# Cross-attention with a routed feed-forward layer on eight cores: new orders on every engine, score products of 64 rows in pairs

## The chip, the cores and the metric

The kernel runs on the eight cores of one Trainium2 chip, with one and the same program on each. A core has five engines that run side by side, each through its own list of instructions in order: TensorE (PE in the profile; PEld are its weight loads), VectorE (DVE), ScalarE (ACT), GpSimd (POOL) and SyncE (SP), which here issues the transfers. They wait for each other by semaphores. The metric is device time in microseconds (us) of the slowest of the eight cores.

## What is computed

Each core takes two of the sixteen batches (x: 128 rows of 256; ctx: 128 rows of 64) through one layer; weights are the same on every core:

```python
x = x + xattn(layernorm(x), ctx, ctx, Wc, bc)
x = x + ffn(layernorm(x), w_router, w_gate, w_up, w_down, amplitudes, ...)

# xattn: 16 heads of 16 in 4 groups; a group shares its keys, which are the values too
scores = einsum('bghsd,bgtd->bghst', qh, kh) * scale
out = einsum('bghst,bgtd->bghsd', softmax(scores), vh)      # then out @ Wc.T + bc

# ffn: 8 bases of 128, mixed by the 4 best of 128 experts, and a shared part of 256
topk_p, topk_idx = top_k(softmax(xt @ w_router), 4)
basis = silu((xt @ w_gate).reshape(T, 8, 128)) * (xt @ w_up).reshape(T, 8, 128)
out = einsum(mix[topk_idx], basis) @ w_down weighted by topk_p / sum(topk_p) * expert_scale
out = out + (silu(xt @ shared_w_gate) * (xt @ shared_w_up)) @ shared_w_down
```

## The kernel before

The orders are written out by hand: each engine has its own block of small functions, and below them the list of calls that is the engine's program. All waits are explicit. `n` is the batch (0 or 1), `h` one of two halves of the heads, `p` one of two pairs of groups, `c` one of two halves of the 256 columns of the model.

**Loads.** SP issues all of them at the start, in one order that the change leaves alone: x[0], ctx, Wc, x[1], bias, the four pieces of w_gate and w_up (512 KB each), router, shared weights, amplitudes and expert_scale, down weights.

**Precise products.** Large products are made from two rounded parts: a weight piece `w_all` is rounded to `w_hi` (`weight_hi`), and `w_lo` is what is left (`weight_lo`); y is split into `yT_hi` and `yT_lo` in the same way. `wide` then makes three products of 128x512 per column half: hi by hi, hi by lo, lo by hi. Piece 0 of w_hi is made on ACT, pieces 1 and 2 on POOL, 3 and 4 on ACT; w_lo of 0 to 3 on POOL and of 4 on DVE.

**Attention.** DVE and ACT write the parts of q (`q_parts`) and k (`k_parts`); PE transposes them (`transpose_q`, `transpose_k`), ACT or DVE carries them from the banks to `qT` and `kT`. `max_scores` makes the scores once only for their row maxima (`maxima`, DVE), which are written into a column of `q_parts`; a second transposition (`transpose_q_max`, carried out as `q_maxT` by ACT) takes them into the products of `scores`, and ACT makes the exponentials (`exps`). In each unit of scores (n, h, p) two groups lie in 128 rows, with zeros in `k_parts` so that a product of 128 rows by 256 columns gives both. `values` makes four products of 32 columns side by side, `transpose_values` and `transpose_attn` bring them into rows and back, DVE divides (`reciprocal`, `divide`). `add_bias` prepares `xcb`, the residual with the bias; `seed_y` puts it into the bank of y and `project` adds the projection. `y_full` carries y to SBUF, `y_hi` and `y_lo` split it, in one piece of 256 columns.

**Feed-forward.** Every gate, up and shared product waits for `y_lo` of its batch. `transpose_x1`, the second statistics, `rsqrt2` (POOL), `route`, and the choice of four on DVE (`best_logits`, `keep_four`, `mark_four`, `choose`) run beside the wide products; `transpose_chosen` and `mix_experts` give the coefficients that `basis` (DVE) needs. `keep_four` copies four numbers of `top8` into `best4`. `square_amplitudes` starts the mixing table from amplitudes and expert_scale. At the end POOL and PE add up the bases, and `down_shared` and `down_mixed` make the output.

## Time and profile before

| | |
|---|---|
| time of the runs, slowest core | 57.71 us median of 3 (57.23 to 58.66) |
| span of the profiled execution (core 1, the slowest of 8) | 55.9 us |
| span of the other cores | 52.9 to 55.7 us |
| busy of the span | PE 79%, PEld 62%, DVE 68%, ACT 51%, POOL 50% |
| shares of the chain that ended last | PE 37%, SP's issues 19%, DVE 19%, a transfer 14% |

The time of a run is that of the span and of what lies around it (launch, end), which the trace of the program does not hold. A row of a timeline gives the start in us from the beginning of the span, the length in us, the engine, the line of the program, the operation, what it writes and reads, and in brackets how long the engine had stood idle and for whom. Equal instructions that follow each other stand in one row ("x4").

### The profile page before, as it was taken

To read this page: it belongs to the slowest core of one execution; us is meant where nothing else is said; L and a number is where in the kernel's file an instruction comes from. 1 tells how busy PE (TensorE), PEld (TensorE's weight loads), DVE (VectorE), ACT (ScalarE), POOL (GpSimd) and SP (SyncE) were. 2 spreads that over 40 slices of the span, in tenths; PEclk is the share of its full clock that TensorE was granted. 3 is DMA by queue.
4 is the path that set the end of the run, shared out by engine and by line. 5 is a ranking of instruction groups with operands and counts; after the bars stand their busy time and mean duration, and the time that the engine had idled before them with its cause. 6 is when DMAs were issued, how large, how long until landed. Compare 5 with 4: busy or idle time off the path is not lost.

```text
span 55.9 us, 961 instructions; the slowest of 8 cores (52.9 to 55.9 us)
## 1 busy us (share of the span) xinstructions
PE 43.9 (79%) x273; PEld 34.7 (62%) x273; DVE 38.2 (68%) x131; ACT 28.8 (51%) x66; POOL 27.8 (50%) x35
## 2 busy tenths in 40 slices
PE   4995995830999980549999999449999999989900
PEld 3762882620894930349848898238887887879600
DVE  3974799984072399996027899899599988565020
ACT  4607673039966773319589962368531540861100
POOL 4034494325999999920000299944000196887000
PEclk9999999999855999995579999999999999999999
DMA  0586889889987300000000000000000000000211
GB/s 0 138 153 173 166 150 182 198 327 394 341 205 233 122 9 0 0 0 0 0 0 6 0 0 0 0 0 0 12 0 0 0 0 0 0 0 0 94 40 53
DMA packets 3876, 4.19 MB, mean 75 GB/s; under 512 B 800, under 2 KB 2848, under 8 KB 3872
## 3 DMA queue, kind: packets, MB, share of 16 engines
q1 hardware_dynamic: 3872, 4.14, 27.5%
q8 instruction: 2, 0.03, 0.2%
q14 instruction: 2, 0.02, 0.1%
HBM read 3.88 MB, written 0.26 MB: 74 GB/s over the span
## 4 chain that ended last, share of the span: by engine, by line
PE 37%; SPq 19%; DVE 19%; DMA 14%; issue 4%; ACT 1%; DVEq 0%; ACTq 0%
PE bank L819 19%; DMA escale<-in_L_ffn_expert_scale 14%; SPq L306 7%; DVE best L1122 4%; SPq L308 4%; DVE amp_sq L1193 3%; DVE xcb L1047 3%; PE bank L785 3%; PE bank L895 3%; PE bank L754 2%; SPq L309 2%; DVE w_lo L1040 2%; PE bank L735 2%; PE bank L900 2%; SPq L312 1%
## 5 line engine op out<-in xcount | busy, mean ns | idle before, releaser
L368 POOL TENSOR_TENSOR w_lo<-w_all,w_hi 128x1024 fp32r<-128x1024 f32 x4 | 10.3, 2566 | 1.9 <-ACT w_hi L540 1.7
L819 PE MATMUL bank<-w_hi,yT_hi 128*128 128x512 f32 (+1 forms) x22 | 9.1, 413 | 0.0
L1055 DVE TENSOR_REDUCE q_parts<-bank 128x4 fp32r<-128x512 f32 x8 | 5.4, 685 | 4.5 <-PE bank L706 4.5
L819 PE MATMUL bank<-w_hi,yT_lo 128*128 128x512 f32 (+1 forms) x22 | 8.2, 374 | 0.0
L819 PE MATMUL bank<-w_lo,yT_hi 128*128 128x512 f32 (+1 forms) x22 | 8.2, 374 | 0.0
L394 POOL TENSOR_TENSOR rstd<-var,neg_half 128x2 f32<-128x2 f32 x2 | 1.5, 754 | 9.1 <-DVE var L1104 9.1
L735 PE MATMUL bank<-q_maxT,kT 128*128 128x256 f32 x16 | 3.9, 366 | 2.2 <-ACT q_maxT L499 2.2
L1168 DVE SCALAR_TENSOR_TENSOR bases<-bank,coeff,gated 128x128 f32<-128x128 f32 x16 | 4.7, 344 | 0.8 <-PE bank L819 0.8
L735 PEld LDWEIGHTS bank<-q_maxT,kT 128*128 128x128 f32 x16 | 2.8, 234 | 3.6 <-ACT q_maxT L499 2.4
L540 ACT ACTIVATE w_hi<-w_all 128x1024 fp32r<-128x1024 f32 x3 | 3.2, 1055 | 3.2 <-DMA w_all<-in_L_ffn_w_gate 3.2
L819 PEld LDWEIGHTS bank<-w_hi,yT_lo 128*128 128x128 f32 x22 | 4.1, 188 | 0.8
L505 ACT ACTIVATE probs<-bank 128x512 f32<-128x512 f32 x7 | 4.1, 603 | 1.0 <-PE bank L735 0.9
L657 PE MATMUL bank<-const-bfloat16-1.0 128*128 128x256 bf16 x18 | 4.0, 415 | 0.8 <-PEq L1355 0.8
L819 PEld LDWEIGHTS bank<-w_hi,yT_hi 128*128 128x128 f32 x22 | 4.2, 192 | 0.5
L819 PEld LDWEIGHTS bank<-w_lo,yT_hi 128*128 128x128 f32 x22 | 4.2, 190 | 0.5
L720 PE MATMUL bank<-ident_r,q_parts 128*128 128x128 f32 x16 | 2.3, 273 | 2.5 <-DVE q_parts L1055 2.5
L706 PE MATMUL bank<-kT,qT 128*128 128x256 f32 x16 | 4.0, 342 | 0.0
L399 POOL TENSOR_TENSOR sum<-bases 128x512 f32<-128x512 f32 x1 | 1.3, 1294 | 5.5 <-DVE bases L1168 5.5
L570 ACT ACTIVATE tanh_g<-bank,rstd 128x512 f32<-128x512 f32 x4 | 2.7, 684 | 2.5 <-PE bank L819 2.4
L363 POOL TENSOR_TENSOR w_hi<-w_all,const-float32-1.0 128x1024 fp32r<-128x1024 f32 x2 | 3.8, 1896 | 0.0
L720 PEld LDWEIGHTS bank<-ident_r,q_parts 128*128 128x128 f32 x16 | 1.8, 154 | 3.0 <-DVE q_parts L1055 3.0
L657 PEld LDWEIGHTS bank<-const-bfloat16-1.0 128*128 128x128 bf16 x18 | 2.5, 142 | 1.8 <-issue 0.7
(140 smaller groups left out, 110.9 us busy)
## 6 DMA issues: line engine op xcount, KB each, us to landing
w_all<-in_L_ffn_w_gate SPq DMA_DIRECT2D x2, 512.0 KB, 10.0
w_all<-in_L_ffn_w_up SPq DMA_DIRECT2D x2, 512.0 KB, 11.3
rows<-in_x SPq DMA_DIRECT2D x2, 128.0 KB, 3.0
wc_sb<-in_L_xattn_Wc SPq DMA_DIRECT2D x1, 256.0 KB, 3.6
w_all<-in_L_ffn_shared_w_gate SPq DMA_DIRECT2D x1, 256.0 KB, 7.0
w_all<-in_L_ffn_shared_w_up SPq DMA_DIRECT2D x1, 256.0 KB, 9.1
down_sb<-in_L_ffn_shared_w_down SPq DMA_DIRECT2D x1, 256.0 KB, 7.0
out<-out_sb SPq DMA_DIRECT2D x2, 128.0 KB, 2.0
```

Of the source, the lines that this page charges most:

```text
L306: sp.dma_start(piece(w_all, i), src.rearrange("(c p) n -> p c n", p=P)[:, :, half * W:(half + 1) * W]).then_inc(w_loaded[i], 16)
L363: nc.gpsimd.tensor_tensor(piece(w_hi, i), piece(w_all, i), nc.const_aps.tensor(1.0, [P, KC, W], F32), ALU.mult).then_inc(w_hi_done[i], 1)
L368: nc.gpsimd.tensor_tensor(piece(w_lo, i), piece(w_all, i), f32(piece(w_hi, i)), ALU.subtract).then_inc(w_lo_done[i], 1)
L505: nc.scalar.activation(probs[n][v][:, :, :].rearrange("t x s -> t (x s)"), ps_score[v % 2][:, :], ACT.Exp, scale=SCORE_SCALE).then_inc(pro ...
L540: nc.scalar.activation(piece(w_hi, i), piece(w_all, i), ACT.Copy).then_inc(w_hi_done[i], 1)
L657: nc.tensor.matmul(dst[:, 0:W // 2], ones[:, 0:P], ones[:, 0:W // 2], start=True, stop=True)
L706: t = nc.tensor.matmul(ps_max[p][:, 2 * T * j:2 * T * (j + 1)], qT[n][:, h, 2 * p + j, :], kT[:, n, p, :, :].rearrange("r a t -> r (a t)") ...
L720: t = nc.tensor.transpose(ps_qmax[:, (2 * p + j) * S:(2 * p + j + 1) * S].bitcast(F32R), q_block(n, h, p, j), ident_r[:, :])
L735: t = nc.tensor.matmul(ps_score[p][:, 2 * S * a:2 * S * (a + 1)], kT[:, n, p, a, :], q_maxT[n][:, h, 2 * p:2 * p + 2, :].rearrange("r j s ...
L819: t = nc.tensor.matmul(ffn_bank(n, what, half)[:, 0:width], l[n][:, c, :], r[:, c, col:col + width], start=(c == 0 and i == 0), stop=(c == ...
L1055: nc.vector.tensor_reduce(places[:, p, :, :, 3 * DH], ps_max[p][:, :].rearrange("s (j a t) -> s j a t", a=2, t=T), AX.X, ALU.max).then_inc ...
L1168: nc.vector.scalar_tensor_tensor(out=bases[n][:, k, :], in0=src, scalar=coeff[n][:, k:k + 1], in1=gated[half][n][:, i * I:(i + 1) * I], op ...
```

## The change

1. **Score products of 64 rows.** `k_parts` and `kT` lose their zeros and half their size. `max_scores(n, h)` and `scores(n, h)` now make both pairs of groups at once: each product takes 64 of the 128 rows, and two such products, in the upper and the lower 64 rows, write to two different banks. `max_scores` makes eight products of 128 columns, `scores` four of 256. `transpose_k` has two transpositions instead of four.
2. **Idle products.** 22 products of ones instead of 18 at the start, and `bridge` and `bridge_late`, 14 more between the first products of attention.
3. **y by halves.** `y_hi` and `y_lo` work on 128 columns each, and a wide product waits for the half that it reads; `y_full(0)` is on DVE.
4. **Other engines.** `weight_hi(0)` goes from ACT to POOL, `weight_hi(2)` from POOL to ACT, the evacuation of the projection `wcT_c` from ACT to DVE, `q_hi(1)` from DVE to ACT.
5. **The best four.** `best_logits` writes straight into `best4`, and `keep_four` overwrites the other four places by a memset; the copy is gone.
6. **The last sum.** POOL's `add_45` and `add_most` go; PE adds the first half and four bases as transpositions (five, where three ordinary products stood).
7. **All orders** are new: `mean_projection` stands behind the first scores, `square_amplitudes` behind `divide(1, 1)`, `add_bias(0)` ahead of the maxima of batch 1, `transpose_chosen(0)` later among the wide products.

The core of the diff:

```diff
-        k_parts = two("k_parts", [P, PAIRS, 3, P], F32R)
+        k_parts = two("k_parts", [P, PAIRS, 2, 4 * DH], F32R)
-        kT = sb("kT", [P, B, PAIRS, 2, T], F32R)
+        kT = sb("kT", [P, B, PAIRS, T], F32R)
...
+            def bridge(count):
+                for _ in range(count):
+                    nc.tensor.matmul(ps_w[:, D:2 * D], ones[:, 0:P], ones[:, 0:W // 2], start=True, stop=True)
+
+            def bridge_late(count):
+                pe.wait_ge(wbar_done, 1)
+                bridge(count)
...
-            def max_scores(n, v):
-                h, p = divmod(v, PAIRS)
+            def max_scores(n, h):
+                pe.wait_ge(qT_done[h][n], 2)
                 pe.wait_ge(kT_done[n], 1)
...
-                for j in range(2):
-                    t = nc.tensor.matmul(ps_max[p][:, 2 * T * j:2 * T * (j + 1)], qT[n][:, h, 2 * p + j, :],
-                                         kT[:, n, p, :, :].rearrange("r a t -> r (a t)"), start=True, stop=True)
-                t.then_inc(max_ps[n], 1)
+                for p in range(PAIRS):
+                    for j in range(2):
+                        for a in range(2):
+                            rows = slice(ROWS * a, ROWS * (a + 1))
+                            t = nc.tensor.matmul(ps_max[a][:, (2 * p + j) * T:(2 * p + j + 1) * T],
+                                                 qT[n][rows, h, 2 * p + j, :], kT[rows, n, p, :], start=True, stop=True)
+                t.then_inc(max_ps[n], 2)
...
-                for a in range(2):
-                    t = nc.tensor.matmul(ps_score[p][:, 2 * S * a:2 * S * (a + 1)], kT[:, n, p, a, :],
-                                         q_maxT[n][:, h, 2 * p:2 * p + 2, :].rearrange("r j s -> r (j s)"),
-                                         start=True, stop=True)
-                t.then_inc(score_ps[n], 1)
+                for p in range(PAIRS):
+                    for a in range(2):
+                        rows = slice(ROWS * a, ROWS * (a + 1))
+                        t = nc.tensor.matmul(ps_score[a][:, 2 * S * p:2 * S * (p + 1)], kT[rows, n, p, :],
+                                             q_maxT[n][rows, h, 2 * p:2 * p + 2, :].rearrange("r j s -> r (j s)"),
+                                             start=True, stop=True)
+                t.then_inc(score_ps[n], 2)
...
-            def y_lo(n):
-                dve.wait_ge(y_done, n + 1)
-                dve.wait_ge(y_hi_done, n + 1)
...
+            def y_lo(n, c):
+                dve.wait_ge(y_hi_done[c], n + 1)
+                dve.wait_ge(y_done[n], 1)
+                nc.vector.tensor_tensor(yT_lo[n][:, c, :], yT[n][:, c, :], f32(yT_hi[n][:, c, :]),
+                                        ALU.subtract).then_inc(y_lo_done[c], 1)
...
-                nc.vector.max(top8[n][:, :], logits[n][:, 0:E]).then_inc(top8_done, 1)
+                nc.vector.max(best4[n][:, :], logits[n][:, 0:E]).then_inc(top8_done, 1)
...
-                nc.vector.tensor_copy(best4[n][:, 0:TOPK], top8[n][:, 0:TOPK]).then_inc(best4_done, 1)
+                nc.vector.memset(best4[n][:, TOPK:8], SPARE).then_inc(best4_done, 1)
...
-            keep_warm(18, bank[3])
+            keep_warm(22, bank[3])
             pe.wait_ge(const_made, 1)
-            mean_projection()
+            transpose_q(0, 0)
             transpose_k(0)
-            transpose_q(0, 0)
+            bridge(2)
             transpose_q(0, 1)
             transpose_k(1)
             max_scores(0, 0)
+            bridge(2)
+            bridge(2)
+            bridge(4)
+            mean_projection()
+            transpose_q_max(0, 0)
             max_scores(0, 1)
...
-            scores(0, 1)
+            bridge_late(4)
```

What this moves, at three places of the programs. First ACT, from the evacuation of the keys (`kT`) to the second `qT` of batch 1; before:

```order
L484 ACTIVATE kT<-bank 128x512 x2
L489 ACTIVATE qT<-bank 128x512
L540 ACTIVATE w_hi<-w_all 128x2x512
L459 ACTIVATE wcT_c<-bank 128x512
L499 ACTIVATE q_maxT<-bank 128x256 x2
L489 ACTIVATE qT<-bank 128x512
```

and now:

```order
L477 ACTIVATE kT<-bank 128x256 x2
L482 ACTIVATE qT<-bank 128x512
L435 ACTIVATE q_parts<-xc,rstd 128x4x2x16 x2
L442 ACTIVATE q_parts<-xc,rstd 128x4x2x16
L452 ACTIVATE wbar<-bank 128x256
L492 ACTIVATE q_maxT<-bank 128x256 x2
```

The rounding of the first weight piece, which needs that piece's transfer, no longer stands ahead of `q_maxT`; four short instructions do.

Then DVE, from the last maxima of batch 0 to y (L1055 and L1070 are `maxima`, `amp_sq` is `square_amplitudes`, `xcb` is `add_bias`); before:

```order
L1055 TENSOR_REDUCE q_parts<-bank 128x2x2 x2
L1222 BN_AGGR bias_mean<-bias_stats 128x2
L1055 TENSOR_REDUCE q_parts<-bank 128x2x2
L1193 TENSOR_TENSOR amp_sq<-amp 128x16
L1060 RECIPROCAL den_rec<-bank 128x8
L1197 TENSOR_REDUCE power<-amp_sq 128x8
L1055 TENSOR_REDUCE q_parts<-bank 128x2x2
L1047 SCALAR_TENSOR_TENSOR xcb<-bias_bc,bias_mean,xc 128x256
L1065 TENSOR_TENSOR attn<-bank,den_rec 128x2x4x16
```

and now, up to the halves of y:

```order
L1070 TENSOR_REDUCE q_parts<-bank 128x2x2 x2
L1007 COPY wcT_c<-bank 128x512
L1075 RECIPROCAL den_rec<-bank 128x8
L1080 TENSOR_TENSOR attn<-bank,den_rec 128x2x4x16
L1070 TENSOR_REDUCE q_parts<-bank 128x2x2 x2
L1075 RECIPROCAL den_rec<-bank 128x8
L1080 TENSOR_TENSOR attn<-bank,den_rec 128x2x4x16
L1062 SCALAR_TENSOR_TENSOR xcb<-bias_bc,bias_mean,xc 128x256
L1001 COPY yT<-bank 128x256
L1075 RECIPROCAL den_rec<-bank 128x8
L1080 TENSOR_TENSOR attn<-bank,den_rec 128x2x4x16
L1103 TENSOR_TENSOR yT_lo<-yT,yT_hi 128x128
```

`amp_sq` is gone from between the maxima, and `xcb` of batch 1 now stands straight ahead of y.

Last POOL, the weight pieces up to `rsqrt2(0)`; before:

```order
L351 TENSOR_TENSOR wc_c<-wc_sb,wbar 128x256 x2
L333 TENSOR_TENSOR rstd<-var_eps,neg_half 128x1
L358 TENSOR_TENSOR q_parts<-q_parts,const-float32-1.0 128x4x2x16 x2
L368 TENSOR_TENSOR w_lo<-w_all,w_hi 128x2x512
L363 TENSOR_TENSOR w_hi<-w_all,const-float32-1.0 128x2x512
L368 TENSOR_TENSOR w_lo<-w_all,w_hi 128x2x512
L363 TENSOR_TENSOR w_hi<-w_all,const-float32-1.0 128x2x512
L368 TENSOR_TENSOR w_lo<-w_all,w_hi 128x2x512
L394 TENSOR_TENSOR rstd<-var,neg_half 128x2
```

and now:

```order
L348 TENSOR_TENSOR wc_c<-wc_sb,wbar 128x256 x2
L340 COPY v_ones<-ctx_sb 128x4x16 x2
L360 TENSOR_TENSOR w_hi<-w_all,const-float32-1.0 128x2x512
L365 TENSOR_TENSOR w_lo<-w_all,w_hi 128x2x512
L360 TENSOR_TENSOR w_hi<-w_all,const-float32-1.0 128x2x512
L365 TENSOR_TENSOR w_lo<-w_all,w_hi 128x2x512 x2
L382 TENSOR_TENSOR rstd<-var,neg_half 128x2
```

The number of long weight instructions is the same; the first is now a rounding that waits for its transfer alone, and the last `w_lo` of the row waits for a rounding on ACT that stands behind `y_hi`.

## Rows read from the trace of the kernel before

**Rows 1.** Spans and granted clock of two cores: the profiled and the fastest
```profile
core 1: 55.9 us, clock 0.939
core 4: 52.9 us, clock 0.968
```
**Rows 2.** The chain of waits that ended last: start, length, what
```profile
11.97 7.84 DMA escale<-in_L_ffn_expert_scale
...
19.84 1.91 DVE amp_sq L1193
...
22.55 1.89 DVE xcb L1047
...
39.49 3.61 PE bank L819 x15
...
53.08 0.42 DVE out_sb L1188
```
**Rows 3.** Timeline, 8.5 to 14 us: first maxima, their transposition, ACT up to q_maxT
```profile
8.58 1.27 DVE L1055 TENSOR_REDUCE q_parts<-bank 128x4 fp32r<-128x512 f32 x2
...
9.90 0.53 PE L720 MATMUL bank<-ident_r,q_parts 128*128 128x128 f32 x4 [0.75 <-DVE q_parts L1055]
...
12.06 1.06 ACT L540 ACTIVATE w_hi<-w_all 128x1024 fp32r<-128x1024 f32 x1 [3.18 <-DMA w_all<-in_L_ffn_w_gate]
...
13.50 0.65 ACT L499 ACTIVATE q_maxT<-bank 128x256 fp32r<-128x256 f32 x2
```
**Rows 4.** Timeline, 19 to 26 us: DVE and POOL
```profile
19.34 0.47 PE L706 MATMUL bank<-kT,qT 128*128 128x256 f32 x2
...
19.82 1.90 POOL L363 TENSOR_TENSOR w_hi<-w_all,const-float32-1.0 128x1024 fp32r<-128x1024 f32 x1
...
21.80 2.35 POOL L368 TENSOR_TENSOR w_lo<-w_all,w_hi 128x1024 fp32r<-128x1024 f32 x1
21.87 0.68 DVE L1055 TENSOR_REDUCE q_parts<-bank 128x4 fp32r<-128x512 f32 x1
22.47 1.96 DVE L1047 SCALAR_TENSOR_TENSOR xcb<-bias_bc,bias_mean,xc 128x256 f32<-128x256 f32 x1
...
25.05 0.47 DVE L1047 SCALAR_TENSOR_TENSOR xcb<-bias_bc,bias_mean,xc 128x256 f32<-128x256 f32 x1
```
**Rows 5.** Timeline, 29 to 50 us: first wide product, the choice of four, waits of PE
```profile
29.87 0.48 PE L819 MATMUL bank<-w_hi,yT_hi 128*128 128x512 f32 x1
...
32.59 3.17 POOL L368 TENSOR_TENSOR w_lo<-w_all,w_hi 128x1024 fp32r<-128x1024 f32 x1
...
33.76 2.03 DVE L1122 COPY best<-top 128x4 f32<-128x4 f32 x1
...
37.20 0.33 PE L808 MATMUL bank<-ident_f,chosen 128*128 128x128 f32 x1 [1.58 <-DVE chosen L1131]
...
40.80 0.16 DVE L1122 COPY best<-top 128x4 f32<-128x4 f32 x1
...
49.18 0.20 PEld L867 LDWEIGHTS bank<-ident_f,shared 128*128 128x128 f32 x2 [0.38 <-DVE shared L1181]
```
**Rows 6.** Stretches: length, busy time of PE, PEld, DVE, ACT, POOL (instructions), PE clock, DMA share, GB/s
```profile
14.90:18.30 3.40, 3.40 (x22) 2.47 (x22) 1.47 (x3) 2.35 (x6) 3.32 (x3) 0.50 0.83 230
...
21.80:25.20 3.40, 1.49 (x12) 1.26 (x13) 3.37 (x9) 0.73 (x2) 2.35 (x1) 1.00 0.00 0
25.20:28.60 3.40, 3.40 (x22) 2.94 (x24) 0.92 (x5) 2.58 (x7) 0.00 (x0) 0.50 0.00 0
28.60:36.00 7.40, 7.02 (x54) 5.44 (x43) 6.50 (x19) 4.95 (x12) 4.19 (x3) 1.00 0.00 1
```
**Rows 7.** Timeline of PE alone, 15.5 to 18.8 us: products of 32 columns between full ones
```profile
16.15 0.67 PE L693 MATMUL bank<-ident_r,q_parts 128*128 128x128 f32 x4
16.75 1.08 PE L754 MATMUL bank<-probs,v_ones 128*32 128x256 f32 x8
17.76 0.99 PE L735 MATMUL bank<-q_maxT,kT 128*128 128x256 f32 x4
```

451 lines of the change are left out of this document (221 added, 230 removed).

## The prediction

> **What bounds the kernel now.** I read the spans of the cores first, then the chain of waits, then the timelines of the places that it names, and last the stretches for the clock. The cores run the same program, yet their spans lie between 52.9 and 55.9 us [rows 1]: something that differs from core to core sits on the path. The chain names it [rows 2]: 7.84 us of a transfer (expert_scale) that releases a DVE instruction at 19.84, then 1.91 us of that instruction (`amp_sq`, 16 numbers a row) and 1.89 us of `xcb`. From there on PE is the chain, with 15 wide products in 3.61 us, 0.24 each.
>
> So the run has two parts, and the first wide product at 29.87 [rows 5] parts them. Ahead of it no engine is full; the path goes back and forth between PE, DVE and ACT, and whatever makes one of them stand still is paid in full. Behind it PE is nearly full, 7.02 of 7.40 us from 28.6 on [rows 6]. The sum of the profiled execution on core 1 is 29.9 to the first wide product, 23.6 from there to the end of the last `out_sb` at 53.50 (53.08 and 0.42 [rows 2]), 2.4 for the last transfer and the end of the span, and 1.8 around the span (57.7, the median, less 55.9; the trace doesn't hold this part, and I let it stay).
>
> **Three stalls ahead of the wide products.**
>
> ACT. The transpositions for the first `q_maxT` end at 10.43 (9.90 and 0.53), but ACT stands still for 3.18 us for a weight transfer, rounds that piece for 1.06, carries out wcT_c, and begins `q_maxT` at 13.50 [rows 3]. The change takes the rounding to POOL and wcT_c to DVE. In their place ACT has three q instructions and `wbar`, which need x[1] and Wc, both long there; at 0.33 each, as the two `q_maxT` in 0.65 took, 1.3 together, they end before the transpositions do, since the two maxima of 1.27 us [rows 3] stand ahead of those. That cover gone, up to 0.4 would be late. Gain 13.50 - 10.43 = 3.1.
>
> `amp_sq`. The products for the last maxima of batch 1 end at 19.81 (19.34 and 0.47), but the maxima run at 21.87 [rows 4], because `amp_sq` stands ahead of them on DVE: it waits for expert_scale, and then for POOL. Its 1.91 us are those of POOL's instruction beside it (19.82 to 21.72), not its own work. It moves behind `divide(1, 1)`, when the transfer has long landed. Gain 21.87 - 19.83 = 2.0.
>
> `xcb`. The first takes 1.96 us with POOL's `w_lo` running, the second 0.47 with POOL idle [rows 4]; attention of both halves and `seed_y` stand behind it. `add_bias(0)` moves ahead of the maxima of batch 1. Gain up to 1.96 - 0.47 = 1.5.
>
> **The head.** `mean_projection` waited for Wc in front of the first transpositions, and these now go first, with two transpositions of k fewer. By the two maxima, which start at 8.58 [rows 3], I put this at 0.8: the transpositions are ready when q is, about 1 us earlier, and a little is given back to the bridges. Fourteen idle products of 256 columns stand in PE's queue. At 0.12 each at the full clock (half of 0.24) the eight ahead of `mean_projection` take 1.0 and are covered by the 1.27 us of maxima; at half clock they take 1.9 and something under 1 us is late. I take 0.
>
> Together 3.1 + 2.0 + 1.5 + 0.8 = 7.4 us off the way to the first wide product.
>
> **What is given back: POOL.** DVE instructions that read two tiles of SBUF waited for POOL's instruction in every case above, and the copy of four numbers took 2.03 us beside `w_lo` against 0.16 without [rows 5]. POOL's `w_lo` itself grew to 3.17 behind a DVE instruction. In the new order POOL rounds the first piece from about 12.0 on (ACT's wait ended there, 12.06) and then runs 1.90 + 2.35 + 1.90 + 2.35 [rows 4] to about 20.6; `w_lo` of piece 2 follows once ACT has rounded it behind `y_hi`. In that time stand both `xcb`, the two halves of `y_lo` and the weighing of attention. The one that hurts is `xcb` of batch 1, straight ahead of y, and then `y_lo`, for which PE waits. Bounds: 0, if each falls between two instructions of POOL, and 2 x 2.4 = 4.8, if two of them catch one whole. I take 2.0, one long instruction caught nearly whole. First steady wide product: 29.9 - 7.4 + 2.0 = 24.5. y's halves let the first three products go sooner, but the second half is behind the same wait.
>
> **The wide stage.** PE stands still 1.58 us for `chosen` and 0.38 for `shared` [rows 5]. The first is the copy's 2.03 in another coat: without it the choice is 1.87 earlier. It becomes a memset, which reads nothing, and `transpose_chosen(0)` stands later, behind five groups of three products (5 x 0.72 = 3.6) instead of three. `choose` can still meet POOL's last `w_lo`; the slack that the move gives is about 0.5. `shared` of batch 1 moves ahead of the last quarters. Both waits go: 23.6 - 2.0 = 21.6. Of this the 60 products of 512 columns (or their like in quarters) are 60 x 0.24 = 14.4; nothing in the change touches them, nor the transposition of y, the router or the down products. The last sum has five short products for three double ones, which is the same.
>
> **The pairs of 64 rows.** Per half of the heads, 1024 columns become 512 in time if the two of a pair run together: 0.48 to 0.24, eight times, 1.9 us of PE, perhaps half on the path. That products in different parts of the array run side by side shows in the eight records of 32 columns that fit in 1.08 us at half clock, where eight of 256 columns one after another would take 8 x 0.24 = 1.9 at half clock (0.12 at full) [rows 7]. Against it stands the change between kinds of products. The rows of 32 columns start 0.07 before the group ahead ends (16.82 against 16.75), and so does the group behind (17.83 against 17.76) [rows 7]: a switch costs little there, at most some 0.1. Sixteen new switches are 0 to 1.6 us, half on the path. I let gain and cost cancel, with ends of -1.0 and +0.8. The Trainium skill (TensorEngine Tiling (Array Packing), section Tiling Modes) has it that going from one tiling mode to another drains TensorE. If a drain is a product's run-out, some 0.2, sixteen of them on the path would be 3.2, and the sum 53.5; the rows above show no such wait.
>
> **The clock.** PE's granted clock was at 0.50, its lower level of 1.2 GHz, in two stretches: 14.9 to 18.3, and 25.2 to 28.6 after one in which PE was busy 1.49 of 3.40 us [rows 6]. A stretch costs up to 1.7 where PE is the path. The new order has fewer holes in attention, but a hole ahead of the wide products while `y_lo` waits. I count no change; ends -1.7 and +1.7.
>
> **Sum.** 24.5 + 21.6 + 2.4 + 1.8 = 50.3 us, against 57.7.
>
> **The rivals.**
> - Nothing is caught on POOL, or the clock stays up: 50.3 - 2.0 = 48.3. For it: POOL's row of work ends about when y is ready. Chance 0.12.
> - POOL catches DVE twice (a long `xcb` and a long `y_lo`): +2, 52.3. For it: five such instructions in one row of POOL's work. Chance 0.14.
> - The pairs don't run together, or every switch drains, as the rule has it: +2 to 3.2, 52.3 to 53.5. Against it: [rows 7]. Chance 0.08.
> - Half the clock for two stretches of the wide stage: +3.4, 53.7. For it: the hole ahead of it; against it: 28.6 to 36.0 ran at 1.00 with holes of 1.58. Chance 0.06.
> - Slower: the groups of 64 rows are much dearer than any product here. There are eight, all on the path of attention; to get from 50.3 past 58.9 each would have to cost 1.1 us more than now, where a group's four products take 0.99 at half clock [rows 7]. Chance 0.03.
> - The change doesn't do what it says: the stalls move to another wait in the same place (x[1], the bridges, `w_hi` of piece 2), and 56 to 58 comes out. Against it: the two transfers that bound are taken off both queues. Chance 0.04.
> - The forecast, 49.3 to 51.5: 0.53.
>
> **How the numbers follow.** The likeliest is 50.3. The range runs from the first rival's 48.3 to 53.0, which takes in the two at 52.3 and leaves out less than 2 in 10. A measurement of this kernel tells 2% from no change (56.6 to 58.9). Faster is all but the last two rivals and a part of their doubt, 0.93; same 0.04; slower 0.03.
>
> **What would show it.** Right: `q_maxT` first at about 9.6 to 10.5; no DVE row near 2 us for `amp_sq` or the four numbers; the first wide products at 22 to 25 and PE without a hole over 0.5 from there on; spans of the cores closer together, since w_gate and expert_scale left the path. Wrong: long rows of `xcb`, `attn_w` or `yT_lo` beside POOL's `w_lo` that add up to over 3 us, a group of 64 rows over 0.6 us at the full clock, or 0.50 in the clock's rows from 25 us on.

## The result and the profile after

The changed kernel takes 47.8 us (median; 47.54 to 47.99), the kernel before beside it 57.9: a ratio of 0.832, with an interval of 0.825 to 0.839. The forecast was 50.3 with a range from 48.3 to 53.0. The direction was right, the gain was 10.1 us instead of 7.4, and the time lies 0.5 us below the range.

| | before | after |
|---|---|---|
| span of the profiled execution, slowest core | 55.9 us (core 1) | 46.1 us (core 3) |
| span of the other cores | 52.9 to 55.7 | 44.8 to 46.0 |
| busy: PE, DVE, ACT, POOL | 79%, 68%, 51%, 50% | 91%, 77%, 61%, 57% |
| first wide product | 29.87 | 22.89 |
| from there to the end of the last `out_sb` | 23.63 | 21.07 |
| from there to the end of the span, and around it | 2.4 + 1.8 | 2.1 + 1.8 |

Spans and granted clock of two cores after, the fastest and the slowest, which answer to [rows 1]:

```profile
core 2: 44.8 us, clock 1.000
core 3: 46.1 us, clock 0.998
```

The chain that ended last on core 3 (start, length, what), beside [rows 2]:

```profile
2.15 5.48 DMA rows<-in_x
...
12.58 1.94 DVE xcb L1062
14.52 1.21 DVE q_parts L1070 x2
...
32.70 4.30 PE bank L824 x18
...
43.54 0.42 DVE out_sb L1201
```

The transfer of expert_scale and `amp_sq` are gone from it. What is left of DVE is one `xcb` and the maxima behind it, and from 15.8 us on all but the last piece is PE. The timeline of core 3 at the places of [rows 3 to 5]:

```profile
10.57 0.66 ACT L492 ACTIVATE q_maxT<-bank 128x256 fp32r<-128x256 f32 x2
...
12.36 1.88 POOL L360 TENSOR_TENSOR w_hi<-w_all,const-float32-1.0 128x1024 fp32r<-128x1024 f32 x1
12.58 1.94 DVE L1062 SCALAR_TENSOR_TENSOR xcb<-bias_bc,bias_mean,xc 128x256 f32<-128x256 f32 x1
...
18.69 2.37 POOL L365 TENSOR_TENSOR w_lo<-w_all,w_hi 128x1024 fp32r<-128x1024 f32 x1
19.23 2.10 DVE L1062 SCALAR_TENSOR_TENSOR xcb<-bias_bc,bias_mean,xc 128x256 f32<-128x256 f32 x1
21.39 0.20 PEld L783 LDWEIGHTS bank<-ident_f,xcb 128*128 128x128 f32 x2 [0.23 <-DVE xcb L1062]
22.89 0.48 PE L824 MATMUL bank<-w_hi,yT_hi 128*128 128x512 f32 x1
23.08 0.28 DVE L1103 TENSOR_TENSOR yT_lo<-yT,yT_hi 128x128 fp32r<-128x128 f32 x1
23.38 2.39 POOL L365 TENSOR_TENSOR w_lo<-w_all,w_hi 128x1024 fp32r<-128x1024 f32 x1 [2.33 <-ACT w_hi L532]
```

Three things are to be seen. `q_maxT` begins 2.9 us sooner. Both `xcb` still last 1.94 and 2.10 us, since each begins beside a long instruction of POOL; yet PE waits for the second for only 0.23. And the second half of `yT_lo` begins 0.30 us ahead of POOL's third `w_lo`, which had waited 2.33 us for ACT's rounding behind `y_hi`, and is not held (on the other cores it begins 0.30 to 0.57 ahead).

Stretches of core 3 (columns as in [rows 6]):

```profile
14.90:18.30 3.40, 3.23 (x33) 2.19 (x33) 3.12 (x7) 2.28 (x6) 3.40 (x2) 1.00 0.75 207
18.30:21.80 3.50, 3.46 (x33) 2.60 (x31) 2.93 (x4) 3.09 (x7) 2.67 (x2) 1.00 0.13 44
21.80:25.20 3.40, 3.40 (x25) 2.36 (x24) 2.23 (x12) 3.16 (x8) 1.82 (x1) 1.00 0.01 2
...
28.60:36.00 7.40, 7.40 (x38) 6.08 (x37) 6.96 (x35) 4.10 (x13) 3.35 (x3) 1.00 0.01 2
```

PE, busy for 1.49 of 3.40 us ahead of the wide products before [rows 6], is now nearly full there too, and the clock stands at 1.00, the level of 2.4 GHz, where two stretches at 0.50 stood. Behind the first wide product no gap is left in PE's rows.

In some of the runs below single cores ran a part of the time at the lower clock; the time is then that of the worst of eight, and the lowest and highest run are given.

### The profile page after: what moved, and what is told of

Its sections match the earlier page's. It is cut to its first block, busy times and chain, and to the rows that moved or that the text cites. A ratio compares the mean times of both kernels' runs of the same rounds, so it can differ in the third digit from the quotient of the medians.

```text
span 46.1 us, 1014 instructions; the slowest of 8 cores (44.8 to 46.1 us)
## 1 busy us (share of the span) xinstructions
PE 41.7 (91%) x302; PEld 32.8 (71%) x302; DVE 35.7 (77%) x131; ACT 28.0 (61%) x69; POOL 26.2 (57%) x32
## 3 DMA queue, kind: packets, MB, share of 16 engines
q1 hardware_dynamic: 3872, 4.14, 32.1%
## 4 chain that ended last, share of the span: by engine, by line
PE 63%; DVE 14%; DMA 12%; SPq 3%; issue 2%
PE bank L824 31%; DMA rows<-in_x 12%; DVE q_parts L1070 7%; PE bank L790 4%; DVE xcb L1062 4%; PE bank L759 4%; PE bank L901 3%; PE bank L724 3%; PE bank L710 3%; PE bank L806 2%; PE bank L906 2%; PE bank L740 2%; PE bank L783 2%; PE bank L773 2%; PE bank L767 1%
## 5 line engine op out<-in xcount | busy, mean ns | idle before, releaser
L365 POOL TENSOR_TENSOR w_lo<-w_all,w_hi 128x1024 fp32r<-128x1024 f32 x4 | 9.8, 2460 | 3.0 <-ACT w_hi L532 2.8
L1070 DVE TENSOR_REDUCE q_parts<-bank 128x4 fp32r<-128x512 f32 x8 | 5.1, 684 | 0.3 <-PE bank L710 0.2
L652 PE MATMUL bank<-const-bfloat16-1.0 128*128 128x256 bf16 x22 | 4.6, 399 | 0.8 <-PEq L1369 0.8
L652 PEld LDWEIGHTS bank<-const-bfloat16-1.0 128*128 128x128 bf16 x22 | 3.0, 141 | 2.0 <-issue 0.7
L1062 DVE SCALAR_TENSOR_TENSOR xcb<-bias_bc,bias_mean,xc 128x256 f32<-128x256 f32 x2 | 4.0, 2020 | 0.0
L330 POOL TENSOR_TENSOR rstd<-var_eps,neg_half 128x1 f32<-128x1 f32 x2 | 1.2, 600 | 4.9 <-DVE var_eps L1020 4.9
L1167 DVE SCALAR_TENSOR_TENSOR gated<-tanh_g,bank 128x512 f32<-128x512 f32 x4 | 2.7, 675 | 0.0
L710 PE MATMUL bank<-kT,qT 64*128 64x128 f32 x32 | 2.6, 284 | 0.0
L790 PE MATMUL bank<-attnT,wcT_c 128*128 128x128 f32 x16 | 2.6, 285 | 0.0
L759 PE MATMUL bank<-probs,v_ones 128*32 128x256 f32 x32 | 2.6, 391 | 0.0
```

The lines of the kernel that those rows point to most:

```text
L365: nc.gpsimd.tensor_tensor(piece(w_lo, i), piece(w_all, i), f32(piece(w_hi, i)), ALU.subtract).then_inc(w_lo_done[i], 1)
L652: nc.tensor.matmul(dst[:, 0:W // 2], ones[:, 0:P], ones[:, 0:W // 2], start=True, stop=True)
L710: t = nc.tensor.matmul(ps_max[a][:, (2 * p + j) * T:(2 * p + j + 1) * T], qT[n][rows, h, 2 * p + j, :], kT[rows, n, p, :], start=True, sto ...
L759: t = nc.tensor.matmul(ps_pv[h][VW * g:VW * (g + 1), 0:2 * S], v_ones[n][:, g, :], probs[n][2 * h + a][:, 2 * p:2 * p + 2, :].rearrange("t ...
L790: t = nc.tensor.matmul(ps_y[n][:, c * S:(c + 1) * S], wcT_c[:, p, c * P:(c + 1) * P], attnT[n][:, p, :], start=False, stop=(p == 1 and c = ...
L1062: nc.vector.scalar_tensor_tensor(out=xcb[n][:, :], in0=bias_bc[:, :], scalar=bias_mean[:, 0:1], in1=xc[n][:, :], op0=ALU.subtract, op1=ALU ...
```

## The experiments

**The idle products.** The changed kernel without the new ones, and without the bridges alone:

```diff
-            keep_warm(22, bank[3])
+            keep_warm(18, bank[3])
...
-            bridge(2)
...
-            bridge(2)
-            bridge(2)
-            bridge(4)
...
-            bridge_late(4)
```

> The changed kernel without its new idle products (18 ones at the start, no bridges). Theory A, the clock: the forecast counted no change of the clock, but the kernel before ran 3.4 us at half the clock on the path ahead of its first wide product, and the idle products are what keeps it up; then without them a stretch at 0.50 comes back between 8 and 25 us and the time rises by 1.0 to 2.5 us, to 48.8 to 50.3. Theory B, POOL: the forecast was too high because POOL held up DVE for less than 2.0 us; then the clock stays up and the time stays within 0.5 of 47.8.

Measured: 52.87 us, ratio 0.930 (0.920 to 0.940), so 5.1 us more than the changed kernel. Spans and clock of two of its cores, and then a stretch pair of each:

```profile
core 0: 51.1 us, clock 0.866
...
core 5: 44.6 us, clock 1.000
```

```profile
core 0: us, PE busy (x) PEld busy (x) DVE busy (x) ACT busy (x) POOL busy (x), PEclk, DMA share, GB/s
8.10:11.50 3.40, 2.13 (x21) 1.56 (x19) 3.25 (x12) 1.92 (x6) 1.94 (x4) 1.00 0.88 248
11.50:14.90 3.40, 3.40 (x30) 2.51 (x28) 3.37 (x5) 2.73 (x6) 3.32 (x5) 0.55 0.97 222
...
core 5: us, PE busy (x) PEld busy (x) DVE busy (x) ACT busy (x) POOL busy (x), PEclk, DMA share, GB/s
8.10:11.50 3.40, 2.84 (x27) 2.02 (x25) 3.38 (x10) 2.55 (x8) 2.38 (x6) 1.00 0.83 174
11.50:14.90 3.40, 3.32 (x36) 2.53 (x38) 2.42 (x6) 3.40 (x8) 2.37 (x2) 1.00 1.00 294
```

The same program takes 44.6 us on a core whose clock stays up, 0.2 less than the fastest core with the idle products, and 51.1 on one whose clock fell behind a stretch in which PE was busy 2.13 of 3.40 us. On the path the idle products cost 0.1 (11.78 us from the first `q_maxT` to the first wide product on core 5, 11.91 on cores 2 and 6 of the changed kernel, where the first `xcb` is not held either); they pay by holding every core at 0.99 or more. The rise was larger than either theory had it.

> The changed kernel with its 22 idle products at the start, but without the 14 of the bridges. Theory A, in the form that the bridges hold the clock: as without any of the new ones, 51 to 54 us with a stretch at 0.50 between 8 and 25 us. In the form that the four more at the start matter: 47 to 47.8, clock at 1.00.

Measured: 47.35 to 50.82 us. In the lowest run all clocks were at 0.993 or more, and the time was that of the changed kernel or a little less. In the other four one to three cores of the eight fell to 0.895 to 0.929, as none did in the ten runs of the changed kernel (0.992 or more). So the four more at the start hold most cores, and the bridges are for the rest; neither form of the expectation fits alone.

**The clock of the kernel before.** Idle products alone, added to it in its two holes, and then in the second hole alone:

```diff
             max_scores(0, 3)
+            idle(16, bank[5])
             scores(0, 0)
...
             scores(1, 0)
+            pe.wait_ge(max_done[1], 3)
+            idle(12, bank[3])
             transpose_q_max(1, 1)
+            idle(12, bank[3])
```

> The kernel before with nothing but idle products added, in the two holes of PE ahead of its stretches at half the clock: 16 ahead of the first scores (PE waits there for q_maxT), and 12 each on both sides of the last transposition of the maxima of batch 1 (PE waits there for amp_sq and xcb). Theory A, the clock: the path ahead of the wide products holds up to two stretches of 3.4 us at 0.50, 1.7 us lost in each; then the clock's rows read 1.00 throughout and the time falls by 1.5 to 3.5 us, to 53.5 to 55.5. If half the clock is hidden behind the waits for DVE and the transfer, it stays within 0.6 of 57.

Measured: 57.22 us beside 57.31; no gain is seen, though the profiled cores stand at 0.969 to 1.000. On its slowest core the row that sets the path is this one, where the transfer has landed late and POOL holds DVE besides:

```profile
21.14 1.51 DVE L1201 TENSOR_TENSOR amp_sq<-amp 128x16 f32<-128x16 f32 x1
```

> The kernel before with idle products in the second hole alone (10 ahead of the last transposition of the maxima and 12 behind it, where PE waits for DVE and xcb). In its own trace seed_y(0) to the first wide product takes 4.14 us on the five cores at full clock and 5.4 to 5.7 on the three slowest, at half clock. Theory A: it takes 4.1 on all cores now and the time falls by 0.8 to 1.4, to about 56.2. Rival: the slowest core is so by its transfers and its POOL; then the time stays within 0.4, although the clock is at 1.00 behind the hole.

(10 products ahead of the transposition here.) Measured: 59.11 us, ratio 1.041 (1.025 to 1.057). From `seed_y(0)` to the first wide product it took 4.1 us on all cores, as expected, but the seed itself came later: where a hole is shorter than the idle products, or begins at half the clock, they are on the path. So half the clock behind the seed is worth 1.25 us on core 1 of the kernel before (5.39 against 4.14), but nothing that can be measured in its time, since other cores are as late by their transfers (core 0, with 4.14 behind the seed, has its first wide product at 29.62, core 1 at 29.87). In its own trace the first wide product comes 6.88 to 6.94 us behind the end of `amp_sq` on six cores, whatever the core, and 8.1 and 8.4 behind it on the two at half the clock.

**`weight_hi(0)`.** Back on ACT, without and with idle products in the hole:

```diff
-            weight_hi(0)              # POOL, ahead of weight_lo(0)
...
+            weight_hi(0)              # ACT, ahead of evacuate_q_max_first(0)
...
+            idle(20, bank[5])         # PE, ahead of scores(0, 0); second kernel alone
```

> The changed kernel with one part undone: weight_hi(0) back on ACT, straight ahead of the first q_maxT, and gone from POOL. The step of the forecast (3.1 us) stands: q_maxT begins at about 13 instead of 10.6, PE waits for it at the first scores, and the time rises by 2.0 to 2.5 us, to about 50. Rival: DVE's first xcb, which ends at 14.5, hides most of it; then the time rises by 0.5 or less.

Measured: 52.31 to 54.98 us, the clocks of the cores between 0.871 and 1.000.

> weight_hi(0) back on ACT ahead of q_maxT, as in the run before, and 20 idle products in the hole that this makes, ahead of the first scores. In the run without them the time was 54.75, with stretches at 0.50 behind the hole. Theory A: most of those 7 us are the clock; with the hole filled the clock stays at 1.00 and what is left is the wait itself, 2.0 to 3.1 us by the step of the forecast, so 49.8 to 51.0. If the wait itself costs that much through the order of the engines, it stays over 53.

Measured: 49.85 us, ratio 0.869 (0.861 to 0.876), the clocks at 0.994 to 1.000. Its timeline, ACT and PE:

```profile
11.43 2.42 PE L664 MATMUL bank<-const-bfloat16-1.0 128*128 128x256 bf16 x20
12.48 1.06 ACT L531 ACTIVATE w_hi<-w_all 128x1024 fp32r<-128x1024 f32 x1 [2.16 <-DMA w_all<-in_L_ffn_w_gate]
13.45 0.64 ACT L491 ACTIVATE q_maxT<-bank 128x256 fp32r<-128x256 f32 x2
```

On this core, the slowest, `q_maxT` is 2.9 us later than on the slowest of the changed kernel, and the time is 2.05 longer. That is the most that the step is worth with the clock held, since the idle products are on the path as well: on cores 3, 5 and 7 `q_maxT` begins at 10.63 to 11.35, and PE comes to the first scores at 13.24 to 13.91, straight behind the idle products. The lowest run without them takes 2.5 us more, with seven of its eight cores at 0.899 to 0.965.

**`amp_sq`.** Back behind the third maxima of batch 1, without and with 16 idle products ahead of the last transposition of the maxima:

```diff
             maxima(1, 2)
+            square_amplitudes()
             maxima(1, 3)
```

> The changed kernel with square_amplitudes back between the maxima of batch 1 (behind the third, as before). The step of the forecast (2.0 us): amp_sq waits for its transfer and then for POOL's w_hi, to about 18.6 at least, 1.0 to 2.0 us later than the last maxima now; 48.8 to 49.8 if the clock holds, and 51 to 53 if the hole of PE brings half the clock (theory A). If the transfer has landed by then and POOL is met late, under 0.5 more.

Measured: 53.19 to 55.49 us. Two cores of the profiled execution show what the two parts are; first DVE and PE of core 0 (span 46.5), then of core 7 (51.4):

```profile
18.09 0.18 DVE L1206 TENSOR_TENSOR amp_sq<-amp 128x16 f32<-128x16 f32 x1 [1.03 <-DMA escale<-in_L_ffn_expert_scale]
...
20.32 0.77 DVE L1206 TENSOR_TENSOR amp_sq<-amp 128x16 f32<-128x16 f32 x1 [3.65 <-DMA escale<-in_L_ffn_expert_scale]
...
21.74 0.75 PE L724 MATMUL bank<-ident_r,q_parts 128*128 128x128 f32 x4 [3.96 <-DVE q_parts L1070]
```

The stretch of core 7 behind that wait:

```profile
21.80:25.20 3.40, 3.40 (x21) 2.19 (x21) 0.68 (x2) 1.26 (x3) 0.00 (x0) 0.50 0.00 0
```

Where the transfer lands at 18.09 the core loses under 1 us; where it lands at 20.3, PE stands for 3.96 us and then runs the next stretch at half the clock. POOL's second `w_lo` parts the cores: on core 0 it begins at 18.10, 0.01 us behind `amp_sq`, which is not held; on the five cores where `amp_sq` begins behind it (18.64 to 20.32), `amp_sq` ends with it, to 0.04 us, at 20.31 to 21.08.

> square_amplitudes between the maxima of batch 1 as in the earlier run of the changed kernel (54.15, half the clock on most cores), with 16 idle products in the hole that it makes. What is left over 47.8 is the wait itself: 1.0 to 2.0 by the step of the forecast, so 48.8 to 49.8; under 0.6 if that step was the clock alone; over 51 if the clock falls all the same.

Measured: 51.06 to 54.54 us. On core 3, the slowest of the profiled execution, DVE waited 4.64 us for the transfer, to 21.86, longer than 16 idle products last, and its clock fell (0.967), so the time does not part the wait from the clock. Four other cores do: their clock stayed at 1.000. The rows of core 0:

```profile
20.09 0.27 DVE L1212 TENSOR_TENSOR amp_sq<-amp 128x16 f32<-128x16 f32 x1 [3.14 <-DMA escale<-in_L_ffn_expert_scale]
...
25.36 0.48 PE L828 MATMUL bank<-w_hi,yT_hi 128*128 128x512 f32 x1
```

On cores 0, 1, 2 and 4 `amp_sq` ends with POOL's `w_lo`, at 20.20 to 20.81, and from the first `q_maxT` to the first wide product it takes 15.6 us, where the six cores of the changed kernel whose `xcb` was held take 12.31 to 12.45. So the wait alone costs 3.1 to 3.3 there, more than the 1.0 to 2.0 expected. The idle products have no part in it: the first wide product follows 5.00 us behind the end of `amp_sq`, as on the three cores of the run without them whose clock held.

**One part alone on the kernel before.** `square_amplitudes` behind `divide(1, 1)`; and `best_logits` into `best4` with a memset:

```diff
-            square_amplitudes()       # behind maxima(1, 2)
...
+            square_amplitudes()       # behind divide(1, 1)
```

> The kernel before with one part of the change alone: square_amplitudes behind divide(1, 1), and the five small steps that follow from it behind those that they follow in the changed kernel. The step of the forecast (2.0 us): the maxima of batch 1 no longer wait for expert_scale and POOL, and the time falls by 1.5 to 2.0, to 55.0 to 55.5. Rival, from the kernel before with idle products (the clock at 1.00, the time not lower by a measurable amount): the transfer and half the clock lie side by side, so that one alone hides behind the other; then the clock stands at 0.50 on the path and the time falls by 0.8 at most.

(The five small steps that follow from `amp_sq` move with it.) Measured: 56.56 us, ratio 0.991 (0.981 to 1.001): under 1.1 us, and not clear of nothing.

```diff
-                nc.vector.max(top8[n][:, :], logits[n][:, 0:E]).then_inc(top8_done, 1)
+                nc.vector.max(best4[n][:, :], logits[n][:, 0:E]).then_inc(top8_done, 1)
...
-                nc.vector.tensor_copy(best4[n][:, 0:TOPK], top8[n][:, 0:TOPK]).then_inc(best4_done, 1)
+                nc.vector.memset(best4[n][:, TOPK:8], SPARE).then_inc(best4_done, 1)
```

> The kernel before with one part alone: best_logits writes into best4 and keep_four is a memset. The step of the forecast: DVE's copy of 2.03 us beside POOL's w_lo goes, PE's hole of 1.58 us ahead of transpose_chosen(0) closes, and the stage from the first wide product to the last out_sb (23.63 us on all cores) gets 1.6 to 1.8 us shorter; the time falls to 55.2 to 55.7. Rival: choose meets the same w_lo one step later and the hole stays over 1.0 us; then it falls by 0.6 at most.

Measured: 57.51 us, ratio 1.003 (0.993 to 1.013); the stage behind the first wide product is 23.2 us instead of 23.63. Its timeline around the choice:

```profile
34.25 0.06 DVE L1122 MEMSET best<- 128x4 f32 x1
35.36 1.01 DVE L1131 SCALAR_TENSOR_TENSOR chosen<-replaced,expo 128x128 f32<-128x128 f32 x1 [0.66 <-ACT expo L559]
...
36.44 0.33 PE L808 MATMUL bank<-ident_f,chosen 128*128 128x128 f32 x1 [0.37 <-DVE chosen L1131]
...
38.75 0.68 PE L801 MATMUL bank<-router_sb,yT 128*128 128x128 f32 x4 [0.58 <-ACT x L535]
```

The copy's 2.03 became 0.06, but `chosen` meets POOL one step later, and PE's wait moves on to the router. Neither part is worth its step alone; each uncovers the next wait.

**Pairs of 64 rows.** The same products, but all with the upper rows first:

```diff
-                    for a in range(2):
-                        rows = slice(ROWS * a, ROWS * (a + 1))
+                for a in range(2):
+                    rows = slice(ROWS * a, ROWS * (a + 1))
+                    for p in range(PAIRS):
```

> The changed kernel with the same products of 64 rows issued in another order: all that take the upper rows first, then all of the lower, so that no two neighbours can run side by side. If the pairs run together, each of the eight groups grows by about 0.2 us and the time by 0.8 to 1.6. If they do not run together, the groups keep 0.43 to 0.61 us and the time stays within 0.3 of 47.8.

Measured: 47.79 us, ratio 0.840 (0.835 to 0.846). The groups on core 3, first of this kernel, then of the changed one:

```profile
12.28 0.67 PE L710 MATMUL bank<-kT,qT 64*128 64x128 f32 x8
13.45 0.50 PE L740 MATMUL bank<-q_maxT,kT 64*128 64x256 f32 x4
```

```profile
13.14 0.66 PE L710 MATMUL bank<-kT,qT 64*128 64x128 f32 x8
...
14.30 0.50 PE L740 MATMUL bank<-q_maxT,kT 64*128 64x256 f32 x4
```

The order makes no difference. A group of four scores takes 0.43 us from its first start to the next group's in both, and that is 1024 columns at 2.4 GHz: the pairs gain nothing. The single starts are less simple. By 17.88 two of four have started:

```profile
17.66 0.38 PE L740 MATMUL bank<-q_maxT,kT 64*128 64x256 f32 x2
```

The two of a pair start 0.001 to 0.008 us apart, and the next pair 0.22 behind, which is what two products of 128 rows took one after the other (0.113 to 0.125 each where they stand back to back, core 5 of the kernel before). In the other order the starts come in pairs as well (0.003 to 0.011 apart), so this run did not keep them from it. Whether the two of a pair run together at half the pace, or only start together, stays open.

**POOL's hold on DVE.** Both `xcb` as sums on POOL ahead of `weight_hi(0)`; and both gone, with `xc` transposed and the bias added on PE by products of one row:

```diff
-            add_bias(0)               # DVE, and add_bias(1)
...
+            center_bias()             # POOL
+            add_bias(0)
+            add_bias(1)
             weight_hi(0)
```

> The changed kernel with both xcb taken from DVE and given to POOL ahead of weight_hi(0), as three sums of 128x256 (some 2.2 us more on POOL). In the trace of the changed kernel the two xcb take 1.94 and 2.10 us beside POOL's long instructions. Theory B turned round (what is given back to POOL is on the path, 1.5 us of it): the time falls by 1.0 to 1.7, to about 46.5. If the waits of the two xcb are hidden behind PE and ACT, it falls by 0.4 at most, and the later weight pieces may cost up to 0.5.

```diff
-                                     xcb[n][:, c * P:(c + 1) * P], ident_f[:, :],
+                                     xc[n][:, c * P:(c + 1) * P], ident_f[:, :],
...
+                    nc.tensor.matmul(ps_y[n][:, c * S:(c + 1) * S], bias_neg[:, c * P:(c + 1) * P], minus[:, :],
+                                     start=False, stop=False, skip_group_check=True)
```

> The changed kernel without xcb: seed_y transposes xc itself and adds the centred bias by two products of one row for each batch (ACT prepares the row). DVE then waits for POOL at neither place, and POOL has no more to do. If POOL's hold is on the path as the forecast had it (2.0), the time falls by 1.2 to 2.0, to about 46.2; if it is mostly hidden, as the two cores that met no hold suggest (0.5 us sooner), by 0.3 to 0.8, to about 47.2; more only if the maxima of batch 1, now earlier, pull the rest along.

Measured: 52.85 us, ratio 0.924 (0.914 to 0.934), and 51.88, ratio 0.914 (0.906 to 0.922): both 4 to 5 us slower than the changed kernel. First DVE and PE of the one with the sums on POOL, then of the other (core 4):

```profile
21.34 1.60 DVE L1118 TENSOR_TENSOR yT_lo<-yT,yT_hi 128x128 fp32r<-128x128 f32 x1
22.87 2.58 DVE L1105 SCALAR_TENSOR_TENSOR attn_w<-attn,wbar 128x256 f32<-128x256 f32 x1
...
25.72 0.80 PE L839 MATMUL bank<-w_hi,yT_hi 128*128 128x512 f32 x1 [1.75 <-DVE yT_lo L1118]
```

```profile
23.04 2.51 POOL L366 TENSOR_TENSOR w_lo<-w_all,w_hi 128x1024 fp32r<-128x1024 f32 x1 [2.53 <-ACT w_hi L538]
...
23.27 2.43 DVE L1108 TENSOR_TENSOR yT_lo<-yT,yT_hi 128x128 fp32r<-128x128 f32 x1
...
25.75 0.66 PE L836 MATMUL bank<-w_hi,yT_hi 128*128 128x512 f32 x1 [1.73 <-DVE yT_lo L1108]
```

In both the hold moved from `xcb` to the instructions behind it (`attn_w`, the second half of `yT_lo`), for which PE does wait, and behind the hole of 1.7 the clock fell on some cores. In the second, `yT_lo` begins 0.23 us behind POOL's instruction, where in the changed kernel it begins 0.30 ahead of it.

The hold made shorter instead, by cutting POOL's long instructions in two, in four, and in two with the last `w_lo` in four; the changed kernel stood beside the last on the same chip:

```diff
-                nc.gpsimd.tensor_tensor(piece(w_lo, i), piece(w_all, i), f32(piece(w_hi, i)),
-                                        ALU.subtract).then_inc(w_lo_done[i], 1)
+                for c in range(KC):
+                    for u in range(parts):
+                        at = slice(PIECES[i] + u * (W // parts), PIECES[i] + (u + 1) * (W // parts))
+                        t = nc.gpsimd.tensor_tensor(w_lo[:, c, at], w_all[:, c, at], f32(w_hi[:, c, at]), ALU.subtract)
+                t.then_inc(w_lo_done[i], 1)
```

> The changed kernel with each long weight instruction of POOL (128x1024, 1.9 to 2.4 us) in two of 128x512, so that a DVE instruction that meets one waits for half as long. If what is given back to POOL is on the path (2.0 us by the forecast), the two xcb of 1.94 and 2.10 fall to about 1.3 and the time by 0.5 to 1.0. If the waits are hidden behind PE, or POOL's row gets longer by as much, it stays within 0.3 of 47.8.

> The same in four of 128x256. The waits fall to about 0.7, and the time by 0.8 to 1.5 if they are on the path; POOL's row gets longer (a sum of 128x256 took 0.75 us there, four make 3.0 where 2.4 stood), so that a w_lo that PE needs may come late: then a hole at the first wide products, up to 2 us, and the time is 48 to 50.

> The changed kernel with POOL's long weight instructions in two of 128x512, as in the run with halves, and the last of them (w_lo of piece 3, which choose met there) in four of 128x256. The waits of both xcb shrink to 1.2 and 0.7 us, the first wide product comes 0.5 us sooner as there, and the stage behind it is back at 21.1 (it was 21.37 with halves): 0.4 to 0.6 us under the changed kernel on the same chip, about 47.3. If DVE's waits for POOL cost what the forecast gave back (2.0), more than 0.8 under it; if nothing of them is on the path, within 0.2.

> The changed kernel once more, unaltered, on the same chip as the run beside it: 47.5 to 48.0 us, the clock at 1.00 on all cores, the first wide product at 21.6 to 22.9.

Measured: halves 47.69 us, ratio 0.833 (0.821 to 0.845); quarters 48.44, ratio 0.854 (0.845 to 0.862), with a hole of 0.64 us at the first wide products, where the second half of `yT_lo` meets POOL's longer row (0.80 us), not for a late `w_lo` as expected; the third 47.82, ratio 0.841 (0.836 to 0.847), and the changed kernel beside it 47.72, ratio 0.841 (0.835 to 0.847). The two `xcb` of the third, on core 4:

```profile
12.09 1.08 DVE L1069 SCALAR_TENSOR_TENSOR xcb<-bias_bc,bias_mean,xc 128x256 f32<-128x256 f32 x1
...
18.33 0.62 DVE L1069 SCALAR_TENSOR_TENSOR xcb<-bias_bc,bias_mean,xc 128x256 f32<-128x256 f32 x1
```

Three quarters of the hold are gone (1.94 and 2.10 became 1.08 and 0.62, where 0.48 is free of it). On the six cores of the changed kernel beside it that met the hold the first wide product is at 22.1 to 22.5, in the third at 21.5 to 22.0; the stage behind it is then 21.4 instead of 21.1, and the time is the same. PE's rows show gaps of under 0.1 us in sum there, but its weight loads name what lengthens the stage (core 3):

```profile
29.49 0.19 PEld L831 LDWEIGHTS bank<-w_hi,yT_hi 128*128 128x128 f32 x1 [0.44 <-DVE yT_lo L1110]
```

The first half of `yT_lo` of batch 1 takes 0.75 us beside POOL's quarters, where it takes 0.27 in the changed kernel, and PE waits for it: 0.35 us pass from the start of `transpose_chosen` to the next product instead of 0.03. So a hold that moved to where PE waits takes back most of what the first wide product had gained.

**The halves of y.** Each wide product waits for both:

```diff
-                pe.wait_ge(y_lo_done[c], n + 1)
+                pe.wait_ge(y_lo_done[0], n + 1)
+                pe.wait_ge(y_lo_done[1], n + 1)
```

> The changed kernel, except that each wide product waits for both halves of y instead of the one that it reads. In its trace the second half is written 0.26 to 0.5 us behind the first three products: the time rises by 0.2 to 0.6 if the halves are on the path, and by 0.1 at most if PE has other work then. Over 1.5 more would mean that the hole costs the clock.

Measured: 48.60 us, ratio 0.860 (0.854 to 0.866), so 0.8 more, above the range expected: the first wide product waits for the second half, and the stage behind it grows by 0.4 besides, all of it behind `transpose_chosen`, where PE now waits for the second half of batch 1 (0.43 us more to the next start on core 3).

## Why the prediction was wrong, by its steps

The miss of 2.5 us lies in the head with 1.6 (22.89 instead of 24.5), in the wide stage with 0.5 (21.07 instead of 21.6) and in the tail with 0.3 (2.1 instead of 2.4).

**The step that failed is "What is given back: POOL ... I take 2.0, one long instruction caught nearly whole".** The mechanism was right, and more than one was caught: both `xcb` were, 1.46 and 1.62 us over their own 0.48. So the sign of being wrong that the prediction gave, long rows of over 3 us in sum, came (1.94 and 2.10), and the time was lower than forecast: the sign looked at DVE and not at PE. What was wrong is that a hold on DVE was counted as a delay of the first wide product. On cores 2 and 6 POOL's first rounding waited for its transfer, and neither `xcb` was held. DVE, POOL and PE of core 2:

```profile
11.68 0.48 DVE L1062 SCALAR_TENSOR_TENSOR xcb<-bias_bc,bias_mean,xc 128x256 f32<-128x256 f32 x1
11.86 2.06 POOL L360 TENSOR_TENSOR w_hi<-w_all,const-float32-1.0 128x1024 fp32r<-128x1024 f32 x1 [0.24 <-DMA w_all<-in_L_ffn_w_gate]
...
21.58 0.48 PE L824 MATMUL bank<-w_hi,yT_hi 128*128 128x512 f32 x1
```

From the first `q_maxT` to the first wide product these two cores take 11.91 us, the other six 12.31 to 12.45: the whole hold is worth 0.4 to 0.5 there, not 2.0. The run with POOL's instructions in parts gives the same 0.5 at the first wide product (11.90 to 11.92), and loses 0.3 of it behind. The rest lies beside PE's own work, which fills the head in the new order: the chain of waits of core 2 is PE and nothing else from 5.47 to 20.05. The prediction had said of the head that "no engine is full" and that every wait is "paid in full"; that was true of the kernel before and not of the changed one. The rival of 48.3, nothing caught or the clock up, came nearest in time: the clock did stay up, but much was caught, and little of it counted. That the second half of `yT_lo` began ahead of POOL's third `w_lo`, by 0.30 us, was luck; the prediction had it held with the rest. The rival of 52.3 is what the two kernels show that moved `xcb`: there the hold falls on y, and costs PE 1.7 us and the clock.

**ACT, 3.1.** `q_maxT` came at 10.57, as forecast within 0.1 of its range. Undone with the clock held it costs 2.05 at most, so a third of the step or more was beside other work.

**`amp_sq`, 2.0.** The place and the cause were right (the products end at 19.81, and the 19.83 of the sum is a slip that changes nothing). Alone on the kernel before it brings 1.1 at most, or nothing; undone in the changed kernel it costs under 1 us where `amp_sq` begins ahead of POOL's `w_lo`, 3.1 to 3.3 with the clock held where it begins behind it, and 5 where the clock falls besides. So this term was too low for the new order, and it is a hold by POOL that PE does wait for.

**`xcb`, 1.5.** That gain did not come; the first `xcb` was held as before. It is part of the same mistake: the cores whose `xcb` was free are only 0.5 ahead.

**The wide stage, 2.0.** The waits went, and the stage lost 2.55 on every core. The term was read too low: PE's row gave 1.58 for the wait for `chosen`, but from start to start it is 1.82 (the two transpositions ahead take 1.96 to the next start, where 0.14 is work). PEld's row of the kernel before says so:

```profile
37.20 0.14 PEld L808 LDWEIGHTS bank<-ident_f,chosen 128*128 128x128 f32 x1 [1.82 <-DVE chosen L1131]
```

The ends of PE's rows hold the run-out of the product ahead. Most of the rest is the wait for `shared` and the last sum, which the prediction had called the same: `zsum`, `most` and the bases take 1.01 us to their next starts before and 0.50 after. And the memset did not do it: alone it brings 0.4, so the rest is the new order of PE and DVE.

**The pairs, 0.** Right in the sum by luck: a gain of about 1 and a cost of about 1 were let cancel, and neither is there. The rival's condition, that the pairs gain nothing, held, and its 52.3 did not come. A group of 1024 columns takes 0.43 on the chain (1024 at 2.4 GHz), about what four products of 128 rows and 256 columns take back to back. The rule of the Trainium skill that a change of tiling mode drains TensorE (TensorEngine Tiling (Array Packing), section Tiling Modes) would have made 53.5 by the prediction's estimate of 0.2 a switch; no such time shows in these groups, whichever order they stand in. The sign of being wrong, a group over 0.6 us at the full clock, came for the maxima as a row (0.66) and not from start to start (0.59).

**y's halves, 0.** Too low: 0.8, since the second half does not stand "behind the same wait" but slips through ahead of POOL's third `w_lo`. Ahead of the first wide product 0.55 of it counts (12.97 to 13.03 us from the first `q_maxT` instead of 12.31 to 12.45, where `xcb` is held).

**The clock, no change, and the idle products, 0.** On core 1, from which the sum was made, half the clock behind the seed cost 1.25 us, and no core of the changed kernel pays it: a term that the prediction put at nothing. In the time of the slowest core it counts for less, as core 0 was nearly as late at the full clock. The new orders without the idle products end at 52.87. And where undoing a step leaves PE standing for 1.7 us, the cores whose clock falls lose 1.6 to 2.7 us more than those whose clock holds (the two kernels that moved `xcb`: 24.7 to 25.8 us behind the first wide product against 23.1); a hole of 0.64, with POOL in quarters, left it at 0.99 or more. The bounds of 1.7 on either side were too narrow for what one core of eight can lose.

How the head's 7.0 us are shared out stays open. The single terms as measured are 2.05 at most for ACT, 3.1 to 3.3 or 1.1 at most for `amp_sq`, 0.55 for y's halves and 1.25 for the clock on core 1, less 0.5 for the hold; they overlap, and the 0.8 of the head was not tried. That the forecast's gains of 7.4 come near is partly luck: ACT and `xcb` brought less than forecast, y's halves and the clock more than nothing.

## What to carry to other kernels

Before a wait is priced, ask whether another engine will be full beside it in the *new* order: two holds of 1.5 us on DVE cost 0.5 together where PE had work, and one cost 1.7 and the clock where PE waited for that very tile. Half a microsecond parts the two, `yT_lo` 0.30 us ahead of POOL's instruction or 0.23 behind it. With eight cores the time is the worst of eight, so read the spread of cores first, and look for what makes a step the same on all of them: idle products that hold the clock were worth 5.1 us although the fastest core loses 0.2 by them. And read a hole from start to start or on the weight loads, not from the modelled end of the product ahead: a wait of 0.35 us stood where PE's rows showed gaps of under 0.1.

## What the runs showed of the hardware

- Products of 64 rows in the upper and the lower half of the array, in neighbouring places and into two banks, gained no time: 0.50 and 0.66 us a group as rows, 0.43 to 0.44 and 0.59 to 0.61 from start to start, in either order, although the two of a pair start within 0.01 us. The products of 32 columns gain: four start within 0.02 us and the next four 0.22 later, and eight of 256 columns take 0.57 on the chain of the changed kernel, where one after another they would be 2048 columns, 0.85. The Trainium skill has different tiles running in parallel (TensorEngine Tiling (Array Packing), section Tiling Modes); the starts agree with that, but for these pairs of rows the time shows no gain, and the measurement decides.
- A DVE instruction that reads two tiles of SBUF waits until the instruction that POOL is in ends: `xcb` 1.94 to 2.10 us beside one of 1.9 to 2.4, 0.62 to 1.24 beside halves, 0.48 without; `attn_w` 2.58. One that begins first is not held: `xcb` 0.48 us with POOL's rounding 0.18 behind it, which then took 2.06 instead of 1.88, and `amp_sq` 0.18 with POOL's `w_lo` 0.01 behind it. The Trainium skill has this as an exclusive hold on a shared port pair (SBUF — State Buffer, section Who interferes with whom); the traces agree.
- The granted clock fell on single cores of one run of one program: 44.6 us at 1.000 and 51.1 at 0.866 side by side, the fallen one behind a stretch with PE busy 2.13 of 3.40 us, the other behind 2.84.
